# Patch spectra in a fused vision kernel: two real-valued transforms and three products in place of four transforms, two products and a sum

## The chip, the cores and the metric

The kernel runs on the 8 cores of one Trainium2 chip, each core with one image of the batch and no traffic between cores. The metric is the device time of the slowest core in microseconds (us), as a median over runs. Engine names: PE is TensorE (PEld its weight loads), DVE is VectorE, ACT is ScalarE, POOL is GpSimd, SP is SyncE (DMA issue). SBUF and PSUM are the on-chip memories; a bank is one of the eight PSUM banks of 512 f32 columns.

## The reference

Per image (48 channels, 64x64): a channel-attention layer, two patch-spectrum layers (L1, L2), and a recurrent scan layer (L3), with group norms between. What is changed is inside L1 and L2:

```python
hidden = conv1x1(x, w_hidden)                        # 288 channels
q, k, v = split(depthwise3x3(hidden), 3)             # 96 channels each
# reshape to 8x8 blocks of 64 values (a row of 64 pixels is a block as stored)
out = irfft2(rfft2(q_patch) * rfft2(k_patch))        # per channel and patch
normed = (out - mean_c) / sqrt(var_c + eps) * gamma + beta
y = conv1x1(v * normed, w_out) + b_out               # then added to x
```

The reshape takes the 64 consecutive values of an image row as one 8x8 patch. So the product of spectra is a circular convolution of q and k inside each group of 64 values, separately for each of 96 channels.

## The kernel before

**Layout.** In L1 and L2 the image is cut into 8 slabs of 8 rows; a slab is 512 pixels, four blocks of 128. For each block PE makes q, k and v together, with 128 pixels on the partitions and 288 columns (96 each): 9 matmul passes over shifted copies (`taps`, line 793) and 2 over `taps_c` (line 800). A block holds two patches of 64 pixels, so every transform is one 128x128 matrix with the same 64x64 matrix twice on its diagonal, applied to 4 x 96 = 384 columns a slab.

**Precision.** ACT saves q and k twice: `qk_hi`, rounded (line 1092), and `qk_now`, whole (1093), and v (1096). POOL forms the remainder `qk_lo` (556). A transform of a slab is then three rounded matmuls into one bank: upper matrix by `qk_hi`, upper by `qk_lo`, lower by `qk_hi` (819). The last half slab (`SECOND_HALF`) uses whole f32 matmuls instead (816), and so does the inverse transform (828). In the trace a whole f32 matmul is two PE instructions and a rounded one is one.

**Spectrum, before.** The transform used is cos+sin (a Hartley transform). `spectrum` makes four: q by cos+sin, q by cos-sin, k by cos, k by sin, each in its own bank of `ps_f`. ACT copies the first two to `xs` (`save_xs`, 1102). DVE multiplies twice and adds (`multiply` 1419, `add_products` 1425) into `zsum`. PE transforms that back with one matrix (`inverse`, 828). Then `stats` and `moments` (1430, 1436), `root` on ACT (1106), `scale_shift` (1442, 1444), `normalise` on ACT (1112), gains on POOL (566 to 574), `turn` (transposes on PE, 838), `save_yt` (1120), `split_yt` (1474), `project` (846, 849), `residual` (1480) and `new_stats` (1408).

**Order.** All engines run orders written out by hand, tied by counting semaphores. An item `i` is a slab 0 to 6, or `FIRST_HALF` (7) or `SECOND_HALF` (8) of the last slab: 9 items a layer. PE's order for slab `o`:

```python
run(conv, l, o, 0)               # also conv 1 here for o in (1, 2)
run(project, l, o - 3)
run(spectrum, l, o - 1)
if o not in (1, 2): run(conv, l, o, 1)
run(conv, l, o, 2)
if o != 1: run(inverse, l, o - 1)    # for o == 1 after conv 3
run(turn, l, o - 2)
if o == SLABS - 1: spectrum(l, FIRST_HALF)
run(conv, l, o, 3)
```

After slab 7 come project(5), inverse(7), spectrum(8), turn(6), inverse(8), project(6), turn(7), turn(8), project(7), project(8). DVE's order in a slab is residual(o-3), multiply and add_products(o-1), stage_pair (o of 1 or 3), new_stats(o-3), stats and moments(o-1), split_yt(o-2), scale_shift(o-1), stage(o+2). ACT's is normalise(o-2), save_qkv 0, save_xs(o-1), save_qkv 1 and 2, save_yt, root, save_qkv 3; for o of 1 and 2 save_qkv 0 and 1 stand before save_xs. POOL's is gain(o-2), low twice, and in L1 two steps of splitting the scan's weights.

**Constants.** The matrices are loaded by POOL's DMA queue during the attention layer: `raw_dft` (rounded by ACT into `dft`, 1071), `whole_dft`, and `eye_and_inverse` (523).

## Time and profile before

| what | value |
|---|---|
| median of 3 runs | 410.74 us (409.54 to 411.62) |
| the profiled execution | 409.87 us |
| its span on the slowest core (7) | 408.0 us, the eight cores 404.7 to 408.0 |
| attention, norms, up to the first spectrum of L1 | about 0 to 90.7 us |
| L1: first spectrum to the last statistics | about 90.7 to 166.5 us |
| L2: the same | about 185.4 to 261.2 us |
| scan L3 and output | about 262 to 408 us |

The span is what the trace covers; 1.9 us of the profiled time lie around it. Times in rows are us from the span's start. The stretches between L1 and L2 are the staging of the next layer's first slab.

### The profile page before, as it was taken

To read this page: it belongs to the slowest core of one execution; us is meant where nothing else is said; L and a number is where in the kernel's file an instruction comes from. 1 tells how busy PE (TensorE), PEld (TensorE's weight loads), DVE (VectorE), ACT (ScalarE), POOL (GpSimd) and SP (SyncE) were. 2 spreads that over 40 slices of the span, in tenths; PEclk is the share of its full clock that TensorE was granted. 3 is DMA by queue.
4 is the path that set the end of the run, shared out by engine and by line. 5 is a ranking of instruction groups with operands and counts; after the bars stand their busy time and mean duration, and the time that the engine had idled before them with its cause. 6 is when DMAs were issued, how large, how long until landed. Compare 5 with 4: busy or idle time off the path is not lost.

```text
span 408.0 us, 13559 instructions; the slowest of 8 cores (404.7 to 408.0 us)
## 1 busy us (share of the span) xinstructions
PE 362.9 (89%) x5058; PEld 336.3 (82%) x5058; DVE 279.3 (68%) x1281; ACT 195.4 (48%) x571; POOL 198.5 (49%) x415
## 2 busy tenths in 40 slices
PE   3579997569999998489999999499999989999996
PEld 3569993569899995378899998299999979999995
DVE  5856855797775648734566656767777766778775
ACT  3667536767755555535775555384124441111110
POOL 7111210245776666052655556355555545555774
PEclk9989999699999999599999999779999997999999
DMA  5878860252222000062222100000000000000011
GB/s 139 223 144 177 154 200 2 46 133 64 68 51 62 18 1 2 0 150 57 61 58 58 31 2 2 1 3 4 3 6 4 3 5 2 6 4 4 27 29 33
DMA packets 15604, 20.77 MB, mean 51 GB/s; under 512 B 8857, under 2 KB 9897, under 8 KB 15506
## 3 DMA queue, kind: packets, MB, share of 16 engines
q1 hardware_dynamic: 13376, 14.20, 14.9%
q0 software_dynamic: 1792, 5.35, 5.4%
q8 instruction: 40, 0.66, 0.7%
q10 hardware_dynamic: 370, 0.35, 0.4%
q14 instruction: 26, 0.21, 0.2%
HBM read 7.51 MB, written 0.79 MB: 20 GB/s over the span
## 4 chain that ended last, share of the span: by engine, by line
PE 73%; DVE 11%; DMA 6%; issue 3%; ACT 3%; POOL 3%; SPq 0%; DVEq 0%; POOLq 0%
PE bank L887 18%; PE bank L793 14%; PE bank L911 9%; PE bank L819 8%; PE bank L722 7%; PE bank L800 4%; PE bank L930 3%; DMA taps<-xh 3%; PE bank L828 3%; PE bank L846 2%; DMA x_rows<-in_x 2%; POOL below L642 2%; PE bank L682 2%; DMA taps_c<-taps 1%; PE bank L838 1%
## 5 line engine op out<-in xcount | busy, mean ns | idle before, releaser
L887 PE MATMUL bank<-fronts,w_part 112*128 112x32 bf16 x2280 | 116.5, 182 | 4.0 <-DVE fronts L1562 1.7
L642 POOL TENSOR_TENSOR below<-fronts 112x64 f32<-112x64 f32 x258 | 75.3, 292 | 64.0 <-DVE fronts L1591 55.4
L887 PEld LDWEIGHTS bank<-fronts,w_part 112*128 112x128 bf16 x2280 | 90.8, 98 | 7.4 <-issue 1.7
L911 PE MATMUL bank<-fronts,w_part 112*128 112x64 bf16 x1149 | 81.4, 199 | 0.0
L1591 DVE TENSOR_TENSOR fronts<-bank,below 112x32 f32<-112x32 f32 x508 | 75.8, 188 | 2.6 <-PE bank L887 2.1
L793 PE MATMUL bank<-w_conv,taps 128*128 128x288 f32 x504 | 77.1, 298 | 0.1
L793 PEld LDWEIGHTS bank<-w_conv,taps 128*128 128x128 f32 x504 | 70.4, 188 | 1.1 <-issue 0.6
L911 PEld LDWEIGHTS bank<-fronts,w_part 112*128 112x128 bf16 x1149 | 58.8, 99 | 0.0
L556 POOL TENSOR_TENSOR qk_lo<-qk_now,qk_hi 128x384 fp32r<-128x384 f32 x30 | 32.1, 1073 | 46.9 <-ACT v_ring L1096 39.7
L1092 ACT CAST qk_hi<-bank 128x192 fp32r<-128x192 f32 x60 | 20.2, 336 | 41.8 <-PE bank L800 36.1
L819 PE MATMUL bank<-qk_hi,dft 128*128 128x384 f32 (+1 forms) x128 | 34.7, 336 | 0.0
L930 PE MATMUL bank<-fronts,one_part 112*128 112x128 bf16 (+3 forms) x195 | 33.8, 228 | 0.4 <-DVE fronts L1591 0.2
L722 PE MATMUL bank<-w_att,taps 128*128 128x288 f32 x196 | 33.4, 315 | 0.0
L722 PEld LDWEIGHTS bank<-w_att,taps 128*128 128x128 f32 x196 | 28.2, 197 | 0.0
L800 PE MATMUL bank<-w_conv,taps_c 128*128 128x288 f32 x112 | 23.5, 297 | 2.4 <-DMA taps_c<-taps 2.4
L819 PEld LDWEIGHTS bank<-qk_hi,dft 128*128 128x128 f32 x128 | 23.1, 188 | 2.5 <-POOL qk_lo L556 2.5
L1430 DVE BATCH_NORM_STATS2 bank<-bank 128x6 f32<-128x96 f32 x64 | 12.4, 259 | 17.8 <-PE bank L828 17.8
L1187 ACT COPY cols_in<-bank 48x64 f32<-48x64 f32 (+1 forms) x66 | 15.4, 233 | 17.3 <-PE bank L930 16.0
L1093 ACT COPY qk_now<-bank 128x192 f32<-128x192 f32 x64 | 22.2, 346 | 1.6 <-PE bank L800 1.6
L1419 DVE TENSOR_TENSOR xs<-xs,bank 128x384 f32<-128x384 f32 (+1 forms) x18 | 9.1, 508 | 19.3 <-PE bank L819 16.5
L1112 ACT ACTIVATE z<-bank,ln_shift,ln_rstd 128x96 f32<-128x96 f32 x60 | 21.3, 449 | 1.7 <-DVE ln_shift L1444 1.7
L819 PE MATMUL bank<-qk_lo,dft 128*128 128x384 f32 (+1 forms) x64 | 21.2, 331 | 0.0
(196 smaller groups left out, 661.2 us busy)
## 6 DMA issues: line engine op xcount, KB each, us to landing
taps<-xm SPq DMA_DIRECT2D x19, 160.0 KB, 2.6
taps<-xh SPq DMA_DIRECT2D x31, 80.0 KB, 2.8
taps<-xm SPq DMA_DIRECT2D x21, 63.0 KB, 3.3
taps_c<-taps SPq DMA_DIRECT2D x30, 40.0 KB, 2.0
taps_c<-taps SPq DMA_DIRECT2D x30, 36.0 KB, 2.0
raw<-in_raw_small SPq DMA_DIRECT2D x1, 720.0 KB, 6.5
raw<-in_taps SPq DMA_DIRECT2D x1, 720.0 KB, 9.5
raw<-in_raw_small POOLq DMA_DIRECT2D x1, 720.0 KB, 7.4
```

The costliest lines, as they stand in the source:

```text
L556: pool.tensor_tensor(qk_lo[:, at, :], qk_now[:, at, :], qk_hi[:, o % 2, at, :].bitcast(F32), ALU.subtract).then_inc(lo_ready, 1)
L642: pool.tensor_tensor(below[0:SPAN, s % BELOWS, at:, :], fronts[0:SPAN, s, at:2, 1:1 + U], upper(s, at, 2 - at)[:, :, 1:1 + U], ALU.subtrac ...
L722: mm = pe.matmul(ps_att[b % QKV_BANKS][:, 0:6 * C], att_pixels(p, o % SLOTS, k), flat(w_att[:, p]), start=(p == 0), stop=(p == ATT_PASSES ...
L793: pe.matmul(ps_qkv[b % 2][:, 0:3 * CQ], pass_pixels(p, o % SLOTS, b), w_conv[l][:, p, :], start=(p == 0), stop=False)
L800: mm = pe.matmul(ps_qkv[b % 2][:, 0:3 * CQ], pass_pixels(p, o % SLOTS, b), w_conv[l][:, p, :], start=False, stop=(p == PASSES - 1))
L819: mm = pe.matmul(spectrum_out(i, n), dft[:, part, f, :], v[:, :, c0:c0 + CQ], start=(t == 0), stop=(t == 2))
L887: mm = pe.matmul(out, w_part[part][0:SPAN, 3 * way + du, :], front[:, :, du:du + U], start=first and du == 0, stop=last and du == 2, skip_ ...
L911: pe.matmul(rest_out(m, part, len(piece)), w_part[order][0:SPAN, 3 * rest_way(run_, m, part) + du, :], front[:, :, du:du + U], start=order ...
L930: mm = pe.matmul(ps_sum[i % 2][:, 0:k * U].rearrange("p (n u) -> p n u", u=U), one_part[0:SPAN, :], upper(first + LAG * part, part, k, ste ...
L1093: now = act.copy(qk_now[:, k, :], ps[:, 0:2 * CQ])
L1112: act.activation(z[:, slab_of(i) % 2, k, :], inverse_out(i)[:, k * CQ:(k + 1) * CQ], ACT.Identity, bias=ln_shift[:, k:k + 1], scale=ln_rst ...
L1591: dve.tensor_tensor(fronts[0:SPAN, m, part, 1:1 + U], ps[0:SPAN, at:at + U], below[0:SPAN, (m - LAG) % BELOWS, part - 1, :], ALU.add).then ...
```

## The change

The 64 real values of a patch have a spectrum in which frequency n and its mirror -n are conjugates. Four frequencies are their own mirror (real), the other 60 form 30 pairs. The change keeps one of each pair: the real parts of 30 pairs and two self-mirrored values in one half of the partitions, the imaginary parts of the 30 pairs and the other two self-mirrored values in the other half. That is 64 values for 64 pixels, 128 for the two patches of a block. The partition order is now (half, patch, 32).

- **Forward**: one matrix instead of four. `spectrum` makes one transform of q and one of k, into two banks that alternate between items (`ps_f[2*(i % 2) + n]`), so a spectrum waits only for the products of item i-2.
- **ACT**: one copy, of q, to `q_freq`.
- **DVE**: three products, no sum: `alike` = q times k on all 128 partitions (re*re and im*im), `crossed` = q of one half times k of the other half (re*im, im*re), as two products on 64 partitions each, whose inputs start at different partitions.
- **Inverse**: two whole f32 matmuls into one accumulation, one matrix for `alike`, one for `crossed`. The first starts on the first product, the second waits for all three.
- **Constants**: `raw_dft` 512 KB to 128 KB, `whole_dft` 256 KB to 64 KB, `eye_and_inverse` 128 KB to 192 KB; the two ACT roundings of `dft` go from 512 to 128 columns.
- The banks for the turned last halves swap (`turn_out`: `ps_f[2]` for item 7, `ps_f[0]` for item 8).

The orders of all engines are kept. The core of the diff:

```diff
+SELF, PAIRED, PRODUCTS = 4, 30, 3
         def spectrum_out(i, n):
-            if i < FIRST_HALF:
-                return ps_f[n][:, 0:BLOCKS * CQ]
-            return ps_f[2 * (i - FIRST_HALF) + n // 2][:, 256 * (n % 2):256 * (n % 2) + BLOCKS // 2 * CQ]
+            blk = blocks_of(i)
+            return ps_f[2 * (i % 2) + n][:, 0:(blk.stop - blk.start) * CQ]
...
         def turn_out(i):
-            return ps_out if i < FIRST_HALF else ps_f[2 * (i - FIRST_HALF)]
+            return ps_out if i < FIRST_HALF else ps_f[2 * (i % 2)]
...
             def spectrum(l, i):
-                wait(pe, prod_done, 2 * (earlier(i) + l * PIECES + 1))
-                wait(pe, sum_ready, earlier(i) + l * PIECES + 1)
+                wait(pe, prod_done, PRODUCTS * (i + l * PIECES - 1))
...
-                for n, (f, c0) in enumerate([(COS_SIN, 0), (COS_MINUS_SIN, 0), (COS, CQ), (SIN, CQ)]):
+                for n, c0 in enumerate((0, CQ)):
                     if i == SECOND_HALF:
-                        mm = pe.matmul(spectrum_out(i, n), whole_dft[:, f, :], qk_now[:, blk, c0:c0 + CQ], start=True, stop=True)
+                        mm = pe.matmul(spectrum_out(i, n), whole_dft[:, :], qk_now[:, blk, c0:c0 + CQ], start=True, stop=True)
                     else:
                         for t, (part, v) in enumerate([(0, hi), (0, lo), (1, hi)]):
-                            mm = pe.matmul(spectrum_out(i, n), dft[:, part, f, :], v[:, :, c0:c0 + CQ], start=(t == 0), stop=(t == 2))
+                            mm = pe.matmul(spectrum_out(i, n), dft[:, part, :], v[:, :, c0:c0 + CQ], start=(t == 0), stop=(t == 2))
                     mm.then_inc(f_done, 1)
...
             def inverse(l, i):
-                pe.wait_ge(sum_ready, i + l * PIECES + 1)
+                pe.wait_ge(prod_done, PRODUCTS * (i + l * PIECES) + 1)
...
-                pe.matmul(inverse_out(i)[:, span(i, CQ)], inverse_dft, flat(zsum[:, :, :])[:, span(i, CQ)], start=True, stop=True).then_inc(inv_done, 1)
+                pe.matmul(inverse_out(i)[:, span(i, CQ)], inverse_dft[0], alike[:, span(i, CQ)], start=True, stop=False)
+                pe.wait_ge(prod_done, PRODUCTS * (i + l * PIECES + 1))
+                pe.matmul(inverse_out(i)[:, span(i, CQ)], inverse_dft[1], crossed[:, span(i, CQ)], start=False, stop=True).then_inc(inv_done, 1)
...
-            def save_xs(l, i, j):
+            def save_xs(l, i):
                 m = i + l * PIECES
-                act.wait_ge(f_done, 4 * m + (j + 1 if i < FIRST_HALF else 2))
-                wait(act, sum_ready, earlier(i) + l * PIECES + 1)
-                act.copy(xs[:, j, span(i, CQ)], spectrum_out(i, j)).then_inc(xs_ready, 1)
+                act.wait_ge(f_done, 2 * m + 1)
+                wait(act, prod_done, PRODUCTS * (earlier(i) + l * PIECES + 1))
+                act.copy(q_freq[:, span(i, CQ)], spectrum_out(i, 0)).then_inc(xs_ready, 1)
...
-            def multiply(l, i, j):
-                m = i + l * PIECES
-                dve.wait_ge(xs_ready, 2 * m + j + 1)
-                dve.wait_ge(f_done, 4 * m + (3 + j if i < FIRST_HALF else 4))
-                at = xs[:, j, span(i, CQ)]
-                dve.tensor_tensor(spectrum_out(i, 3) if j else at, at, spectrum_out(i, 2 + j), ALU.mult).then_inc(prod_done, 1)
-
-            def add_products(l, i):
-                m = i + l * PIECES
-                dve.wait_ge(prod_done, 2 * m + 2)
+            def multiply(l, i):
+
+                m, at = i + l * PIECES, span(i, CQ)
+                k_freq = spectrum_out(i, 1)
+                dve.wait_ge(xs_ready, m + 1)
+                dve.wait_ge(f_done, 2 * m + 2)
                 wait(dve, inv_done, earlier(i) + l * PIECES + 1)
-                dve.scalar_tensor_tensor(out=flat(zsum[:, :, :])[:, span(i, CQ)], in0=xs[:, 0, span(i, CQ)], scalar=1.0, in1=spectrum_out(i, 3), op0=ALU.mult, op1=ALU.add).then_inc(sum_ready, 1)
+                dve.tensor_tensor(alike[:, at], q_freq[:, at], k_freq, ALU.mult).then_inc(prod_done, 1)
+                for own, other in ((slice(0, HALF), slice(HALF, 128)), (slice(HALF, 128), slice(0, HALF))):
+                    dve.tensor_tensor(crossed[own, at], q_freq[own, at], k_freq[other, :], ALU.mult).then_inc(prod_done, 1)
```

## Rows read from the trace of the kernel before

**Rows 1.** The page: busy us of each engine (share of the span), instructions.
```profile
PE 362.9 (89%) x5058; PEld 336.3 (82%) x5058; DVE 279.3 (68%) x1281; ACT 195.4 (48%) x571; POOL 198.5 (49%) x415
```

**Rows 2.** Engines by stretch: us, busy of each (instructions), PE's granted clock, DMA share.
```profile
90.00:166.50 76.50, 72.73 (x468) 65.16 (x468) 53.78 (x156) 46.15 (x155) 47.70 (x52) 0.99 0.16 36
184.60:261.20 76.60, 72.89 (x468) 65.38 (x468) 48.81 (x151) 46.26 (x155) 40.06 (x42) 1.00 0.15 35
24.00:60.00 36.00, 35.68 (x272) 35.50 (x273) 25.38 (x86) 22.28 (x51) 6.18 (x12) 0.95 0.76 173
```

**Rows 3.** Chain that ended last, from item 5 to item 6 of L1: start, us, what.
```profile
137.56 2.14 PE bank L819 x12
139.69 1.20 PE bank L793 x9
...
142.61 0.64 PE bank L828 x2
143.26 0.44 PE bank L838 x4
...
147.32 2.14 PE bank L819 x12
```

**Rows 4.** Groups by form: count, busy us, mean ns, idle before and releaser.
```profile
L1419 DVE TENSOR_TENSOR xs<-xs,bank 128x384 f32<-128x384 f32 x14 | 7.8, 554 | 18.5 <-PE bank L819 16.5 <-ACT xs L1102 1.9
...
L828 PE MATMUL bank<-zsum,eye_and_inverse 128*128 128x384 f32 x28 | 11.5, 492 | 0.3 <-DVE zsum L1425 0.2
```

**Rows 5.** Timeline of DVE in L2: sum of items 4 and 5, statistics of slabs 2 and 3.
```profile
225.26 0.55 DVE L1425 SCALAR_TENSOR_TENSOR zsum<-xs,bank 128x384 f32<-128x384 f32 x1
225.74 0.68 DVE L1408 BATCH_NORM_STATS2 x_stats<-x_rows 64x6 f32<-64x512 f32 x1
...
235.05 0.55 DVE L1425 SCALAR_TENSOR_TENSOR zsum<-xs,bank 128x384 f32<-128x384 f32 x1
235.63 0.69 DVE L1408 BATCH_NORM_STATS2 x_stats<-x_rows 64x6 f32<-64x512 f32 x1
```

**Rows 6.** Timeline: the residual of slab 2 and of slab 3.
```profile
127.67 0.74 DVE L1480 SCALAR_TENSOR_TENSOR x_rows<-bank,b_out,x_rows 64x512 f32<-64x512 f32 x1 [1.07 <-PE bank L846]
...
137.59 0.75 DVE L1480 SCALAR_TENSOR_TENSOR x_rows<-bank,b_out,x_rows 64x512 f32<-64x512 f32 x1 [0.29 <-PE bank L846]
```

**Rows 7.** Timeline of L2's start: inverse of item 0, then item 1.
```profile
190.28 0.81 PE L828 MATMUL bank<-zsum,eye_and_inverse 128*128 128x384 f32 x2
...
195.46 0.94 ACT L1102 COPY xs<-bank 128x384 f32<-128x384 f32 x2
...
196.06 0.56 DVE L1419 TENSOR_TENSOR xs<-xs,bank 128x384 f32<-128x384 f32 x1 [1.92 <-ACT xs L1102]
...
197.12 0.55 DVE L1425 SCALAR_TENSOR_TENSOR zsum<-xs,bank 128x384 f32<-128x384 f32 x1
...
197.73 0.91 PE L828 MATMUL bank<-zsum,eye_and_inverse 128*128 128x384 f32 x2
```

**Rows 8.** Timeline in L1, item 3: POOL's last product, the turn of it.
```profile
131.07 1.01 POOL L570 TENSOR_TENSOR z<-z,v_ring 128x384 f32<-128x384 f32 x1
...
133.33 0.60 PE L838 MATMUL bank<-eye_and_inverse,z 128*96 128x128 f32 x4
```

**Rows 9.** Timeline, end of L1: the last half's spectrum, turn, inverse and statistics.
```profile
157.15 1.57 PE L816 MATMUL bank<-qk_now,whole_dft 128*128 128x192 f32 x8
...
159.25 0.61 PE L838 MATMUL bank<-eye_and_inverse,z 128*96 128x128 f32 x4 [0.54 <-POOL z L574]
...
159.89 0.59 PE L828 MATMUL bank<-zsum,eye_and_inverse 128*128 128x192 f32 x2
...
160.14 0.69 DVE L1408 BATCH_NORM_STATS2 x_stats<-x_rows 64x6 f32<-64x512 f32 x1
...
160.75 0.41 DVE L1430 BATCH_NORM_STATS2 bank<-bank 128x6 f32<-128x96 f32 x2
```

**Rows 10.** Timeline at the end of attention: ACT's first work after the roundings.
```profile
67.33 0.59 ACT L1075 COPY x_rows<-bank 128x512 f32<-128x512 f32 x1 [2.38 <-DVE x_stats L1412]
```

More of the change, by code:

```diff
@@ L52 @@
 SUM = 4
-COS_SIN, COS_MINUS_SIN, COS, SIN = range(4)
+SELF, PAIRED, PRODUCTS = 4, 30, 3
 PASSES, TAPS, ATT_PASSES = 11, 9, 7
@@ L103, in build @@
         qk_lo = put("qk_lo", BLOCKS, 2 * CQ, dtype=F32R)
[L104 to L107 removed]
+        dft = put("dft", 2, 128, dtype=F32R)
+        eye_and_inverse = put("eye_and_inverse", 3, 128)
+        eye, inverse_dft = eye_and_inverse[:, 0, :], [eye_and_inverse[:, 1 + n, :] for n in range(2)]
+        q_freq, alike, crossed, z = put("q_freq", BLOCKS * CQ), put("alike", BLOCKS * CQ), put("crossed", BLOCKS * CQ), put("z", 2, BLOCKS, CQ)
         yt_hi, yt_lo = put("yt_hi", SLAB, dtype=F32R), put("yt_lo", SLAB, dtype=F32R)
@@ L1737, in _layout, with both @@
     cos, sin = np.cos(np.pi / 4 * turns), np.sin(np.pi / 4 * turns)
-    both = np.zeros((128, 5, 128), f)
-    for n, m in enumerate((cos + sin, cos - sin, cos, sin, (cos + sin) / 64)):
+    mirror = [8 * (-(n // 8) % 8) + -n % 8 for n in range(64)]
+    own = [n for n in range(64) if mirror[n] == n]
+    pairs = [n for n in range(64) if mirror[n] > n]
+    assert len(own) == SELF and len(pairs) == PAIRED
+    forward, alike, crossed = (np.zeros((64, 2, 32)) for _ in range(3))
+    for n, (real, imaginary) in enumerate([(k, k) for k in pairs] + [(own[0], own[2]), (own[1], own[3])]):
+        forward[:, 0, n] = cos[:, real]
+        forward[:, 1, n] = sin[:, imaginary] if n < PAIRED else cos[:, imaginary]
+        alike[:, 0, n] = cos[:, real] / (32 if n < PAIRED else 64)
+        alike[:, 1, n] = -cos[:, imaginary] / 32 if n < PAIRED else cos[:, imaginary] / 64
+        if n < PAIRED:
+            crossed[:, :, n] = sin[:, real, None] / 32
+    def both(m):
+        t = np.zeros((2, 64, 2, 2, 32), f)
         for r in range(2):
-            both[64 * r:64 * r + 64, n, 64 * r:64 * r + 64] = m
-    digits, exponent = np.frexp(both[:, 0:4])
+            t[r, :, :, r] = m
+        return t.reshape(128, 128)
+    whole = both(forward)
+    digits, exponent = np.frexp(whole)
     upper = np.ldexp(np.round(digits * 4096) / 4096, exponent).astype(f)
-    out["whole_dft"] = np.ascontiguousarray(both[:, 0:4])
-    out["dft"] = np.stack([upper, both[:, 0:4] - upper], 1)
-    out["eye_and_inverse"] = np.stack([np.eye(128, dtype=f), both[:, 4]], 1)
+    out["whole_dft"] = whole
+    out["dft"] = np.stack([upper, whole - upper], 1)
+    out["eye_and_inverse"] = np.stack([np.eye(128, dtype=f), both(alike).T, both(crossed).T], 1)
     return x, out
```

39 lines of the change are left out of this document (13 added, 26 removed).

## Prediction

> **What bounds the kernel now.** I read the page first: PE is busy 89% of the span, far ahead of the others [rows 1]. Then the engines by stretch, because only L1 and L2 contain the changed code. In each of the two stretches of 76.5 us PE is busy for 73, at a granted clock of 0.99 to 1.00, which is the 2.4 GHz level, while DVE, ACT and POOL have 40 to 54 us each [rows 2]. The reader should see that PE's queue sets the pace there, so that a matmul saved inside a slab is worth its time, until another engine's chain is met. Then the chain that ended last, for the price of PE's pieces. One slab runs from 137.56 to 147.32, 9.76 us, and nearly all of it is PE: the spectrum takes 2.14 us for its 12 matmuls, the inverse 0.64 us for its 2 instructions, the turn 0.44 [rows 3]. These chain durations are what a piece costs in the queue. The mean of one record overstates it, since matmuls overlap: 28 records of the inverse at 492 ns would be 13.8 us, where 11.5 are busy and 14 times 0.64 are 9.0 [rows 3, 4]. Last I looked for the places where PE waits on what the change touches: the second item of each layer and the end of each layer, told below.
>
> **The change on PE.** The spectrum keeps 6 of 12 matmuls of 384 columns: 2.14 x 6/12 = 1.07 us saved per whole slab. The inverse becomes two whole f32 matmuls where one was, at the same size: 0.64 us added [rows 3]. Net 0.43 us saved per whole slab. So more than half of what the forward side gives, the inverse takes back.
>
> **Ordinary items (0 and 2 to 6, twelve in all).** Is the gain kept? Call S the start of the spectrum. PE reaches the inverse at S + 5.05 now (137.56 to 142.61) [rows 3], so at S + 3.98 afterwards. What must be ready is: the transform of k, S + 1.07, plus the tail from issue to reader, for which I take 0.27 (the inverse takes 0.91 when PE starts it from a stop and 0.64 in the stream) [rows 3, 7], so S + 1.34. The one copy of q runs beside it: q is there at S + 0.54 + 0.27, and a copy takes 0.47 (two took 0.94) [rows 7], S + 1.28. So DVE can begin at about S + 1.35.
>
> The cost of three products comes from rows for shape and for spacing. A DVE product of 384 columns takes 0.55 us [rows 4]. An instruction on 64 partitions is not cheaper and one whose inputs start in different halves is not dearer: the residual reads PSUM in the lower half, and takes 0.74 us for slab 2 (x_rows in the lower half) and 0.75 for slab 3 (x_rows in the upper half) [rows 6]. But spacing differs. After the sum on all partitions, the statistics of the lower half start 0.48 us behind the sum's start (225.26 to 225.74), those of the upper half 0.58 (235.05 to 235.63), though the sum takes 0.55 both times [rows 5]. So a change of half costs the overlap, 0.1 us. The second product reads k in the upper half after one that read from 0, the third moves q, output and k: I take 0.58 for both. The triple then lasts 0.58 + 0.58 + 0.55 = 1.71 us; with 0.48 it would be 1.51. The Trainium skill, "VectorE: DVE Perf Modes", section "Two Vector instructions with no wait between them", states that an instruction whose input or output starts in another quadrant than the last one's in that memory is held until all earlier ones have finished; the trace agrees with 0.58 against 0.48, and by a triple without that hold the whole sum below would be a saving of 5.6 us instead of 5.2.
>
> Products are ready at S + 1.35 + 1.71 + 0.05 = S + 3.11, PE asks at S + 3.98 for the first and 0.64 later for the last. The cover is 0.9 us. Without it each crossed product would be worth its own 0.58. DVE had two products and a sum before and has three products now: its load is unchanged, ACT's falls by one copy a slab. The next place is the turn: POOL's last product ends at 132.08 and PE begins the turn at 133.33 [rows 8], 1.25 us of slack, of which the shorter slab takes 0.43. The wait of a spectrum for POOL's `qk_lo` goes back to the last convolution of the slab before, and what lies between is not touched. The looser bank wait (item i-2) buys nothing, since PE is two convolutions and an inverse behind the products anyway. Twelve items at 0.43 give 5.16 us.
>
> **Item 1 of each layer.** Here only one convolution lies between spectrum and inverse, and ACT first normalises and saves two blocks. In L2 the first product starts at 196.06, the sum at 197.12, and PE, which had run dry, starts the inverse at 197.73 [rows 7]. The first copy releases the first product, and the copy's start hangs on ACT's queue, not on PE, so the start of 196.06 stays relative to the inverse of item 0. Then 1.71 us of products and 0.05: the crossed ones are ready at 197.82, 0.09 later than the sum is used now. The first inverse matmul hides in the wait. So this item loses 0.09 where it could have won 0.43: 2 x -0.09 = -0.18. Bounds: +0.11 each with products 0.48 apart; with crossed products of double length (0.55 more each, for want of a row of this very form) -1.2 each.
>
> **End of each layer.** The halves save 0.66 and 0.72 us of PE forward, but the chain there is another. The turn of item 6 waits for POOL and starts at 159.25 [rows 9], which hangs on the inverse of item 6 through statistics, ACT and POOL, none of it changed. The last inverse stands behind that turn in PE's queue. The turn costs 0.44 [rows 3], so PE is free at 159.69. Two instructions of 192 columns last 0.59 [rows 9]; two more at 0.18 (the eight of L816: 1.57 less a tail of 0.3, over 7) make 0.95, to 160.64. The statistics of the last half start at 160.75 now, held by DVE's x_stats, which began at 160.14 and will begin earlier, as three half-size products end sooner than the last sum did [rows 9]. So the gain is 0.1, not the 0.4 on PE: twice, 0.2. Bounds 0 and 0.4 each.
>
> **At nothing.** The roundings of `dft` get shorter under cover: behind them ACT is idle for 2.38 us until it works on at 67.33 [rows 10]. On POOL's DMA queue the number of loads stays; 128 to 192 KB for `eye_and_inverse` and 576 KB less elsewhere lie in the attention stretch, where PE is busy 35.7 of 36 us although the DMA share is 0.76 [rows 2], so I see no gain from the lighter queue (bounds: 0 and 0.3 us, the idle there). The scan is not touched.
>
> **Sum.** 5.16 - 0.18 + 0.2 = 5.2 us. Against the profiled execution, 409.87 (span 408.0 and 1.9 around it), this is 404.7. The median of the three runs, 410.74, stands 0.87 above that execution, and from it the sum would be 405.5. I give the middle, 405.1, and the rivals' times stand on the same middle, 410.3.
>
> **Rivals.**
> 1. *The crossed products are dear.* If reading the other half doubles them to 1.1 us, ordinary items still pass (S + 3.11 + 1.1 = S + 4.2 against S + 4.62 for the last inverse matmul), item 1 loses 1.2 instead of 0.09 and each layer's end 0.4: 5.2 - 2.2 - 0.8 = 2.2 saved, 408.1. For it: no row has this exact form. Against it: the residual's 0.01. Chance 0.10.
> 2. *Slower: the same mechanism taken further.* Ordinary items stall from the point where a crossed product lasts over 0.55 + (4.62 - 3.11)/2 = 1.3 us, and the kernel gets slower than before from about 1.4. At four times, 2.2 us, each ordinary item stalls 1.8 us and item 1 3.4: 12 x 1.8 + 2 x 3.4 - 5.2 = 23 slower, 433. Chance 0.03.
> 3. *Another engine's chain takes over.* The slab shortens and PE waits for the turn's input or `qk_lo` instead. It decides where slack is under 0.43; shown is 1.25. With all of it gone in the ordinary items nothing is left of 5.16: 410.3, as before. For it: POOL, DVE and ACT have 60 to 70% of the stretch [rows 2] and orders written by hand. Chance 0.09.
> 4. *The clock.* If the granted clock in L1 and L2 fell to the 0.95 of the attention stretch [rows 2], 146 us of PE work would grow by 5%, 7.3 us, and the time would be 405.1 + 7.3 = 412.4. Against it: PE stays as dense as before. Chance 0.03.
> 5. *More than forecast.* Products 0.48 apart, the end of a layer at its upper bound, a little from the lighter queue: 5.2 + 0.4 + 0.6 + 0.3 = 6.5 saved, 403.8. Chance 0.08.
>
> **How the numbers follow.** The forecast holds 0.67. About 0.5% (2 us) is what a measurement of this kernel can tell from no change. Faster: 0.67 + 0.08 + 0.06 of rival 1 and 0.02 of rival 3 = 0.83; same: 0.04 + 0.07 = 0.11; slower: 0.06. The range goes from 402.6 (6.5 saved and the runs' own 1.2 us below the median) to 408.6 (rival 1, with 0.5 for the runs).
>
> **What would show it.** In the profile after: 6 matmuls of 384 columns in about 1.07 us and a four-instruction inverse in about 1.28 on the chain; slabs of 9.33 instead of 9.76 us; first product about 1.35 after the spectrum's start; products 0.58 apart at 0.55 each; in item 1 a PE wait for `crossed`, longer than the one for `zsum`; x_stats ahead of the last half's inverse, not behind it. Wrong would be: crossed products over 0.7 us, slab times that stay at 9.76 with a new wait at the turn or before the spectrum, or a clock under 0.97 in the layers.

## The result and the profile after

The changed kernel takes 405.94 us as a median of 4 runs (405.16 to 406.23), the kernel before beside it 410.61 (409.54 to 411.62): ratio 0.9895, 95% interval 0.9865 to 0.9924. The medians are 4.7 us apart where 5.2 were forecast, and the time is 405.9 where 405.1 was. The ratio is taken over the single runs and is not the quotient of the two medians; by it the saving is 4.3 us (3.1 to 5.5). Repeated, the same pair is 3.4 us apart (below). In a few executions the cores of one die take up to 20 us longer at a lower granted clock; they are left out of every time and ratio here. The traces show that one term of the sum, the gain of item 0 in L1, came out with the wrong sign: 0.76 us lost for 0.43 gained, which is almost a quarter of the forecast gain.

The page of the changed kernel (core 5, span 404.3) answers to [rows 1]: busy us, share, instructions. Under it the engines in L1 and L2, which answer to [rows 2].

```profile
PE 358.8 (89%) x4990; PEld 326.5 (81%) x4990; DVE 282.1 (70%) x1281; ACT 187.4 (46%) x553; POOL 198.5 (49%) x415
```

```profile
89.00:164.50 75.50, 69.96 (x434) 59.53 (x434) 56.70 (x158) 42.48 (x146) 47.75 (x53) 1.00 0.16 36
181.50:256.00 74.50, 69.80 (x434) 59.66 (x434) 48.65 (x149) 42.41 (x146) 40.79 (x43) 1.00 0.16 37
```

PE has 68 instructions and 4 us less, ACT 18 fewer, DVE the same number. The granted clock in both layers is 1.00, the 2.4 GHz level. But L1 takes 1 us more than L2, where before they were alike, and DVE is busy 56.7 us in L1, 3 us more than before (in 1 us less time).

The chain that ended last, through item 5 to item 6 of L1, answers to [rows 3] (start, us, what).

```profile
136.72 1.07 PE bank L817 x6
137.79 1.20 PE bank L792 x9
...
140.71 0.64 PE bank L826 x2
141.35 0.65 PE bank L828 x2
142.00 0.44 PE bank L838 x4
...
146.07 1.06 PE bank L817 x6
```

The slab lasts 9.35 us where it lasted 9.76. The timeline of the same item shows what the forecast left to cover:

```profile
136.55 0.35 PE L817 MATMUL bank<-qk_hi,dft 128*128 128x384 f32 x1
...
137.88 0.55 DVE L1418 TENSOR_TENSOR alike<-q_freq,bank 128x384 f32<-128x384 f32 x1 [0.38 <-PE bank L817]
...
138.47 1.14 DVE L1420 TENSOR_TENSOR crossed<-q_freq,bank 64x384 f32<-64x384 f32 x2
...
140.12 1.00 POOL L569 TENSOR_TENSOR z<-z,v_ring 128x384 f32<-128x384 f32 x1
...
140.55 0.81 PE L826 MATMUL bank<-alike,eye_and_inverse 128*128 128x384 f32 x2
...
141.84 0.60 PE L838 MATMUL bank<-eye_and_inverse,z 128*96 128x128 f32 x4
```

The products begin 1.33 us after the spectrum, end at 139.61, and PE comes for them at 140.55: 0.94 us of cover, and the turn still has 0.72 behind POOL's last product. The groups by form (mean ns), which answer to [rows 4], show that no product is dear:

```profile
L1420 DVE TENSOR_TENSOR crossed<-q_freq,bank 64x384 f32<-64x384 f32 x28 | 15.5, 553 | 0.9
L828 PE MATMUL bank<-crossed,eye_and_inverse 128*128 128x384 f32 x28 | 11.6, 497 | 0.8 <-DVE crossed L1420 0.8
L826 PE MATMUL bank<-alike,eye_and_inverse 128*128 128x384 f32 x28 | 11.6, 495 | 0.1
L1418 DVE TENSOR_TENSOR alike<-q_freq,bank 128x384 f32<-128x384 f32 x14 | 7.7, 554 | 14.1 <-ACT q_freq L1102 9.9 <-PE bank L817 4.2
```

Item 1 of L2, the chain (answers to [rows 7]):

```profile
193.83 0.55 DVE alike L1418
...
194.42 0.56 DVE crossed L1420
...
195.00 0.56 DVE crossed L1420
...
195.61 0.91 PE bank L828 x2
```

Three products, 0.59 and 0.58 apart, and PE waits for the last.

**Item by item.** To see where the time went I cut each layer at the start of `stats` (the four statistics of an item, one DVE group an item): from the first spectrum S to item 0's, then from item to item; medians over the eight cores, in us.

| stretch | S to 0 | 0 to 1 | 1 to 2 | 2 to 3 | 3 to 4 | 4 to 5 | 5 to 6 | S to 6 |
|---|---|---|---|---|---|---|---|---|
| L1 before | 5.90 | 7.64 | 9.78 | 9.78 | 9.93 | 9.78 | 9.74 | 62.55 |
| L1 after | 6.66 | 8.18 | 8.94 | 9.36 | 9.50 | 9.35 | 9.34 | 61.34 |
| L2 before | 5.91 | 7.56 | 9.79 | 9.78 | 9.92 | 9.78 | 9.78 | 62.52 |
| L2 after | 5.47 | 7.67 | 9.50 | 9.36 | 9.50 | 9.35 | 9.34 | 60.18 |

L2 gives 2.34 us, where the forecast has 6 x 0.43 - 0.09 = 2.49. L1 gives 1.21. Its slabs from item 3 on give 0.40 to 0.43 each, those of L2 0.42 to 0.44; its first three items together give -0.46 where L2's give 0.62. Item 0 of L1, an ordinary item to the forecast, comes 0.76 *later*. The next two stretches of L1 look odd but cost nothing: 8.18 + 8.94 is 17.12, and L2 has 7.67 + 9.50 = 17.17. There a fourth weight build stands in front of item 1's statistics and lasts 1.57 us instead of 0.86, which moves the cut between the two. So what L1 lacks against L2, 1.16 us, is item 0's. For the rest, again by medians over cores: end of L1 13.50 to 13.15, end of L2 13.50 to 13.53, and from the last norm of L2 to the end (the scan, which the change does not touch) 146.72 to 147.24.

This is the start of L1 in the kernel before (core 7) and then in the changed one (core 5), each with the first spectrum, DVE and POOL (other rows left out):

```profile
90.29 3.17 DVE L1358 SCALAR_TENSOR_TENSOR w_conv<-w_conv,first_consts,raw 128x864 fp32r<-128x864 f32 x3
90.51 0.34 PE L819 MATMUL bank<-qk_hi,dft 128*128 128x384 f32 x1
...
92.96 1.39 POOL L556 TENSOR_TENSOR qk_lo<-qk_now,qk_hi 128x384 fp32r<-128x384 f32 x1 [3.59 <-PE bank L819]
93.38 0.55 DVE L1419 TENSOR_TENSOR xs<-xs,bank 128x384 f32<-128x384 f32 x1
```

```profile
89.96 3.94 DVE L1355 SCALAR_TENSOR_TENSOR w_conv<-w_conv,first_consts,raw 128x864 fp32r<-128x864 f32 x3
90.17 0.34 PE L817 MATMUL bank<-qk_hi,dft 128*128 128x384 f32 x1
...
91.54 1.45 POOL L555 TENSOR_TENSOR qk_lo<-qk_now,qk_hi 128x384 fp32r<-128x384 f32 x1 [2.50 <-PE bank L817]
...
93.82 0.54 DVE L1418 TENSOR_TENSOR alike<-q_freq,bank 128x384 f32<-128x384 f32 x1
...
95.58 0.91 PE L828 MATMUL bank<-crossed,eye_and_inverse 128*128 128x384 f32 x2 [0.26 <-DVE crossed L1420]
```

Three weight builds for L2 (`build_combined(2, 0)` to `(2, 2)`, on DVE at the head of slab 1 of L1) stand in front of item 0's products; the fourth stands in slab 2. The order of DVE given at the top leaves all four out. POOL's `qk_lo` of slab 1 waits until item 0's spectrum has read the old one, and the shorter spectrum frees it earlier: 1.37 us after the spectrum's start instead of 2.45. There it runs into the builds: it waits for the second (1.45 us, alone 1.00), and the third waits for it. The three take 3.94 us instead of 3.17, and the third 1.88 instead of 1.11. So the first product starts at S + 3.65 instead of S + 2.87 (the cores: 3.62 to 4.09, before 2.87 to 3.33), and PE, which now asks earlier, has run dry.

### The profile page after: what moved, and what is told of

Its sections match the earlier page's. It is cut to its first block, busy times and chain, and to the rows that moved or that the text cites. A ratio compares the mean times of both kernels' runs of the same rounds, so it can differ in the third digit from the quotient of the medians.

```text
span 404.3 us, 13352 instructions; the slowest of 8 cores (401.5 to 404.3 us)
## 1 busy us (share of the span) xinstructions
PE 358.8 (89%) x4990; PEld 326.5 (81%) x4990; DVE 282.1 (70%) x1281; ACT 187.4 (46%) x553; POOL 198.5 (49%) x415
## 4 chain that ended last, share of the span: by engine, by line
PE 54%; DVE 15%; POOL 11%; issue 9%; DMA 5%; ACT 4%; POOLq 0%; SPq 0%; DVEq 0%
PE bank L792 12%; PE bank L887 11%; POOL below L641 9%; PE bank L721 7%; PE bank L911 5%; PE bank L817 3%; PE bank L799 3%; PE bank L828 2%; DMA taps<-xh 2%; PE bank L826 2%; DMA x_rows<-in_x 2%; PE bank L930 2%; PE bank L846 2%; PE bank L681 2%; PE bank L838 1%
## 5 line engine op out<-in xcount | busy, mean ns | idle before, releaser
L792 PE MATMUL bank<-w_conv,taps 128*128 128x288 f32 x504 | 77.3, 299 | 0.4 <-ACT v_ring L1096 0.2
L792 PEld LDWEIGHTS bank<-w_conv,taps 128*128 128x128 f32 x504 | 70.2, 188 | 2.0 <-ACT v_ring L1096 0.9
L770 PE MATMUL bank<-w_conv,taps 128*128 128x288 f32 x72 | 14.2, 376 | 7.5 <-DVE taps L1301 7.5
L799 PEld LDWEIGHTS bank<-w_conv,taps_c 128*128 128x128 f32 x112 | 17.7, 188 | 3.3 <-DMA taps_c<-taps 3.3
L770 PEld LDWEIGHTS bank<-w_conv,taps 128*128 128x128 f32 x72 | 13.8, 265 | 7.6 <-issue 7.6
L1195 ACT COPY cols_h<-bank 112x128 f32<-112x128 f32 (+1 forms) x16 | 4.2, 264 | 32.6 <-PE bank L930 32.6
```

What stands on the lines that cost most here:

```text
L770: pe.matmul(banks[k][:, 0:3 * CQ], pass_pixels(p, 0, k), w_conv[l][:, p, :], start=(p == 1), stop=False)
L792: pe.matmul(ps_qkv[b % 2][:, 0:3 * CQ], pass_pixels(p, o % SLOTS, b), w_conv[l][:, p, :], start=(p == 0), stop=False)
L799: mm = pe.matmul(ps_qkv[b % 2][:, 0:3 * CQ], pass_pixels(p, o % SLOTS, b), w_conv[l][:, p, :], start=False, stop=(p == PASSES - 1))
```

## The experiments

The second column is the median of a kernel's runs; ratios stand against the kernel before in the same call. The columns behind the ratio come from one profiled execution of each kernel, as the median of its cores: "L1" and "L2" are S to 6 of the table above, "first product" is from S.

| kernel | us | ratio, 95% interval | first product L1 | L1 | L2 | last stretch | span |
|---|---|---|---|---|---|---|---|
| before (profiled once) | 410.61 | 1 | 3.02 | 62.55 | 62.52 | 146.72 | 406.3 |
| changed | 405.94 | 0.9895 (0.9865 to 0.9924) | 3.87 | 61.34 | 60.18 | 147.24 | 402.2 |
| again | 405.66 | 0.9909 (0.9883 to 0.9936) | 3.77 | 61.26 | 60.18 | 147.09 | 402.0 |
| pool_held | 404.46 | 0.9885 (0.9866 to 0.9904) | 3.10 | 60.90 | 60.19 | 147.07 | 401.6 |
| builds_later | 404.80 | 0.9904 (0.9877 to 0.9930) | 1.62 | 60.81 | 60.17 | 147.01 | 401.7 |
| no_second_inverse | 398.33 | 0.9731 (0.9708 to 0.9754) | 3.69 | 58.71 | 55.44 | 146.97 | 395.1 |
| builds_in_gaps | 405.73 | 0.9905 (0.9885 to 0.9926) | 1.62 | 61.09 | 60.17 | 147.23 | 402.4 |
| gaps_copy_first | 405.20 | 0.9893 (0.9869 to 0.9918) | 1.62 | 60.51 | 59.59 | 147.07 | 400.6 |
| one_uncrossed | 405.49 | 0.9892 (0.9862 to 0.9922) | 3.88 | 60.29 | 59.51 | 148.17 | 402.6 |
| same_addresses | 405.70 | 0.9908 (0.9884 to 0.9933) | 3.88 | 61.34 | 60.17 | 147.17 | 402.3 |
| pool_held_copy_first | 403.58 | 0.9862 (0.9841 to 0.9884) | 3.10 | 60.34 | 59.60 | 147.12 | 400.8 |
| builds_later_copy_first | 403.00 | 0.9852 (0.9834 to 0.9869) | 1.62 | 59.86 | 59.60 | 146.99 | 400.0 |
| before_builds_later | 408.88 | 1.0004 (0.9983 to 1.0025) | 1.86 | 62.41 | 62.53 | 146.72 | 405.1 |
| before_inverse_twice | 418.62 | 1.0228 (1.0201 to 1.0255) | 3.10 | 67.02 | 67.04 | 146.38 | 414.5 |

The span is the median of the eight cores, so it is free of the one core that is slowest. The kernel before had 410.61 us in the first call and 409.04, 409.31 and 409.16 in the three others, which ran on three different chips, so runs of different calls are compared through their stretches and not by their times.

**again.** The changed kernel, no edit.

> The changed kernel once more, as the reference on this chip. 405.9 us, ratio to before 0.989. From the first spectrum matmul to the statistics of item 6: 61.2 to 61.5 us in L1, 60.2 in L2 (before: 62.55 and 62.5). If the 0.5 us by which the untouched scan was longer in the first profile (147.2 against 146.7 from the last norm to the end) is chance, it is gone or turned round here; if it belongs to the program, it is back.

It is 3.4 us faster here (405.66 against 409.04; by the ratio 3.7), and the stretches repeat within 0.15 us. The changed kernel shows 405.9 and 405.7; it is the kernel before that shows 410.6 in one call and 409.0 in the other.

**pool_held.** POOL waits for the third build before its `qk_lo` of slab 1:

```diff
                 pool.wait_ge(qkv_ready, BLOCKS * (o + l * SLABS) + 2 * j + 2)
+                if l == 0 and o == 1 and j == 0:
+                    pool.wait_ge(w_built[2], 3)
```

> The changed kernel with one wait more: in L1, POOL's first qk_lo of slab 1 waits until DVE has built three pieces of L2's weights. Theory A (the shorter spectrum releases POOL earlier, its product then overlaps DVE's weight build and stretches it from 3.2 to 3.9 us, so the first products of L1 come late): the build returns to 3.1 to 3.2 us, the first product of L1 starts about 3.0 instead of 3.65 to 4.1 us after the first spectrum matmul, L1's stretch falls from 61.2-61.5 to about 60.5, the kernel gains 0.7 to 0.9 us on the plain changed one. Rival B (L1's start is late only because three products with a change of half last 0.1 to 0.2 us longer): nothing changes, 61.2 to 61.5.

The first product is back at 3.10 (2.85 to 3.33), the figure of before. Cores 0 and 1 of this run, DVE and POOL:

```profile
87.61 3.17 DVE L1357 SCALAR_TENSOR_TENSOR w_conv<-w_conv,first_consts,raw 128x864 fp32r<-128x864 f32 x3
90.70 0.55 DVE L1420 TENSOR_TENSOR alike<-q_freq,bank 128x384 f32<-128x384 f32 x1
90.92 1.01 POOL L557 TENSOR_TENSOR qk_lo<-qk_now,qk_hi 128x384 fp32r<-128x384 f32 x1 [4.23 <-DVE w_conv L1357]
91.28 1.14 DVE L1422 TENSOR_TENSOR crossed<-q_freq,bank 64x384 f32<-64x384 f32 x2
92.32 1.00 POOL L557 TENSOR_TENSOR qk_lo<-qk_now,qk_hi 128x384 fp32r<-128x384 f32 x1 [0.39 <-ACT v_ring L1098]
92.45 1.55 DVE L1275 SCALAR_TENSOR_TENSOR xm<-xh,first_consts,xn 128x640 fp32r<-128x640 f32 x1
```

```profile
93.19 0.89 DVE L1275 SCALAR_TENSOR_TENSOR xm<-xh,first_consts,xn 128x640 fp32r<-128x640 f32 x1
...
93.47 1.47 POOL L557 TENSOR_TENSOR qk_lo<-qk_now,qk_hi 128x384 fp32r<-128x384 f32 x1 [0.80 <-ACT v_ring L1098]
```

The builds take 3.17 us again, so the lengthening was POOL's doing. The rows show more of it. POOL at 90.92 lies beside DVE products that read one operand from PSUM, and neither is longer. Two instructions that both read twice from SBUF hold each other up: on core 0 POOL is first, and DVE's `xm` lasts 1.55 us; on core 1 `xm` is first by 0.28, keeps its 0.89, and POOL lasts 1.47. That new meeting splits the cores: item 0's statistics come at 5.6 us on the odd cores and 6.5 on the even, and L1 takes 60.55 and 61.2. Half the cores got back 0.6 us of L1, the others 0.3, so that the median is 60.90 and not the 60.5 expected.

**builds_later** moves the builds out of item 0, **builds_in_gaps** to another place in the same slabs:

```diff
-                    if l == 0 and o == 1:
-                        build_combined(2, 0)
-                        build_combined(2, 1)
-                        build_combined(2, 2)
...
-                    if l == 0 and o == 2:
-                        build_combined(2, 3)
+                    if l == 0 and o in (2, 4, 5, 6):
+                        build_combined(2, (2, 4, 5, 6).index(o))
                     run(stats, l, o - 1)
```

In builds_in_gaps the added lines stand further down instead:

```diff
                     run(scale_shift, l, o - 1)
+                    if l == 0 and 2 <= o <= 5:
+                        build_combined(2, o - 2)
```

> The changed kernel with DVE's four weight builds for L2 taken from in front of L1's first products and spread over slabs 2, 4, 5 and 6. Theory A: the first product starts about 1.35 us after the spectrum, L1's stretch becomes that of L2, 60.2 us, and the kernel gains 1.0 to 1.3 us on the plain changed one: 404.7. Rival B: L1's stretch stays at 61.2 or more. Rival C (the builds only move the collision with POOL): they stall an inverse elsewhere, and the stretch stays over 60.8.

> The changed kernel with L2's four weight builds on DVE moved out of the front of L1's first products into slabs 2 to 5, behind scale_shift, where POOL computes little. Spread over slabs 2, 4, 5 and 6 in front of the statistics they left 60.8 us for L1's stretch, because one of them met POOL and held up an inverse. Theory A (all of L1's shortfall is weight builds and their collisions with POOL): L1's stretch becomes 60.2 us like L2's, 404.4 us in all. Rival E (L1 keeps 0.6 us for POOL's extra work there): it stays at 60.8.

Item 0 is now exactly that of L2: statistics at 5.47. Yet L1 stays at 60.8 and 61.1 where L2's 60.2 was to be had. The chain of builds_later, core 4:

```profile
99.33 1.87 DVE w_conv L1355
101.20 0.69 DVE bank L1425 x4
...
103.28 1.16 POOL qk_lo L555
104.49 1.32 PE bank L817 x6
```

and of builds_in_gaps, same core (a build of 1.11 us began at 103.86):

```profile
104.41 1.45 POOL qk_lo L555
...
105.90 1.32 PE bank L817 x6
```

In the first the build, itself stretched to 1.87, holds up the statistics, and through them ACT, POOL and PE (item 1 lasts 8.49 instead of 7.67; 8.49 and 8.94 together are 0.26 over L2's). The greater loss is in slab 5, where item 4 to 5 lasts 9.86 instead of 9.35. There POOL's last product meets the third build and takes 2.19 us instead of 1.00, and PE waits for it at the turn (core 4):

```profile
126.72 2.19 POOL L569 TENSOR_TENSOR z<-z,v_ring 128x384 f32<-128x384 f32 x1
126.96 1.09 DVE L1355 SCALAR_TENSOR_TENSOR w_conv<-w_conv,first_consts,raw 128x864 fp32r<-128x864 f32 x1
...
129.06 0.61 PE L838 MATMUL bank<-eye_and_inverse,z 128*96 128x128 f32 x4 [0.34 <-POOL z L569]
```

In the second the items are right at the start (5.47, 7.67) but slabs 2 to 4 last 9.73, 9.81 and 9.73 instead of 9.50, 9.36 and 9.50: POOL's `qk_lo`, 1.00 us alone, takes 1.45 beside the build, and PE stands still for it. So my belief that a build behind `scale_shift` costs nothing fell. In these two kernels a build costs L1 0.2 to 0.5 us where it meets POOL at the wrong moment.

**before_builds_later.** The builds_later edit on the kernel before.

> The kernel before with the four weight builds for the second layer in slabs 2, 4, 5 and 6, as in the changed kernel with the builds later (first layer 60.8 there). Theory A (what the change lacked in the first layer is only item 0's wait for the builds): with the builds out of item 0 on both sides the change is worth the forecast 2.5 us in the first layer, so this one takes 60.8 + 2.5 = 63.3 us there, 0.7 more than before's 62.55, because a build in slab 2 holds back the statistics here too. Theory B (GpSimd's chain bounds the shortened slabs beside the builds, and the longer slabs of before hide it): first layer 62.0 to 62.6 here, and the change is worth 1.2 to 1.8 with the builds later. Second layer 62.5 in both. Last stretch of the program: 146.7 if the layout of before makes it shorter, 147.0 to 147.3 if not.

There the move is worth next to nothing: first product at 1.86 instead of 3.02, but item 0's statistics stay at 5.89, L1 is 62.41 (62.55), and the time is the same (1.0004). Before, PE asked for item 0's sum at S + 5.05, and the builds lay under that cover. With the builds later on both sides the change is worth 62.41 - 60.81 = 1.6 us in L1, theory B's number (1.2 to 1.8); theory A's 2.5 fell here. So the builds in front of item 0 were not all of it: a slab 0.43 us shorter has less room for the same instructions of DVE and POOL, in L1 where both have extra work.

**no_second_inverse** leaves out the second inverse matmul of the changed kernel; **before_inverse_twice** adds a second one to the kernel before:

```diff
-                pe.matmul(inverse_out(i)[:, span(i, CQ)], inverse_dft[0], alike[:, span(i, CQ)], start=True, stop=False)
-                pe.wait_ge(prod_done, PRODUCTS * (i + l * PIECES + 1))
-                pe.matmul(inverse_out(i)[:, span(i, CQ)], inverse_dft[1], crossed[:, span(i, CQ)], start=False, stop=True).then_inc(inv_done, 1)
+                pe.matmul(inverse_out(i)[:, span(i, CQ)], inverse_dft[0], alike[:, span(i, CQ)], start=True, stop=True).then_inc(inv_done, 1)
```

```diff
-                pe.matmul(inverse_out(i)[:, span(i, CQ)], inverse_dft, flat(zsum[:, :, :])[:, span(i, CQ)], start=True, stop=True).then_inc(inv_done, 1)
+                pe.matmul(inverse_out(i)[:, span(i, CQ)], inverse_dft, flat(zsum[:, :, :])[:, span(i, CQ)], start=True, stop=False)
+                pe.matmul(inverse_out(i)[:, span(i, CQ)], inverse_dft, flat(zsum[:, :, :])[:, span(i, CQ)], start=False, stop=True).then_inc(inv_done, 1)
```

> The changed kernel without the second inverse matmul: the imaginary part of the product is left out of the result, its products are still made. The price of the second matmul by the sum is 0.64 us for each of 12 ordinary slabs, and in item 1 of each layer and item 0 of L1 the wait for the crossed products goes too (about 1.2 us each). Theory A (PE sets the pace, chains of the others have slack): L2's stretch 60.2 - 6 x 0.64 - 1.2 = 55.2 us, about 11 us less in all, 395. Rival D (another engine's chain takes over once a slab is 0.64 shorter still): under 0.3 us a slab, about 401.

> The kernel before with each inverse transform done twice into the same sum (the second product with the same operand added), so its output is not the reference's. Theory A (TensorE bounds the slab, a second inverse is 0.64 us in each of 14 and, at the first slabs, only 0.3 to 0.6 of them show): second layer's stretch 62.5 + 6 x 0.64 + 0.5 = 66.8 us, first layer's the same 66.8, span about 415.0, some +8.6 us. Theory B (part of a matmul on this path is hidden by waits in the first layer): first layer under 66, second 66.8. And the last stretch of the program, the scan and what follows, which no edit touches: if it comes out at 146.7 as in the one profile of before, the 0.4 us more in all the changed kernels is theirs; if it comes out at 147.0 to 147.3 it is chance or how the time since the start falls.

Added to the kernel before, the second inverse costs 67.02 - 62.55 = 4.47 us in L1 and 4.52 in L2: seven times 0.64, in every item, the first two too (theory A expected less there). Its slab on the chain, L2, core 1:

```profile
208.11 2.16 PE bank L819 x12
...
213.20 0.65 PE bank L828 x2
213.85 0.65 PE bank L829 x2
214.49 0.44 PE bank L839 x4
```

Taken from the changed kernel it gives 60.18 - 55.44 = 4.74 in L2 (0.65 in an ordinary slab), but only 2.6 in L1, and 7.3 in the time where 11 were expected. The price of the matmul is what the forecast said; L1 can't give it all back. Its first two items give almost nothing (6.55 and 8.18 instead of 6.66 and 8.18), as PE waits there for DVE, which has the builds, and from item 2 to 3 nothing (9.37 and 9.36), as the turn then waits for POOL's last product `z`. That is how near L1 stands to another engine's chain.

**one_uncrossed** makes `crossed` as one product on 128 partitions, without crossing the halves:

```diff
-                for own, other in ((slice(0, HALF), slice(HALF, 128)), (slice(HALF, 128), slice(0, HALF))):
-                    dve.tensor_tensor(crossed[own, at], q_freq[own, at], k_freq[other, :], ALU.mult).then_inc(prod_done, 1)
+                dve.tensor_tensor(crossed[:, at], q_freq[:, at], k_freq, ALU.mult).then_inc(prod_done, 1)
```

> The changed kernel with one crossed product on 128 partitions, in which no half is exchanged, in place of two on 64: the exchange of halves is left out, so the result is a different one. Two DVE instructions a piece instead of three. By the sum the third product costs nothing in ordinary slabs (0.9 us of cover) and 0.58 us where DVE sets the pace: item 1 of each layer and item 0 of L1. So L2's stretch 59.6 instead of 60.2, L1's 60.0 instead of 61.2 to 61.5, 404.0 in all. Rival F (DVE's load sets the pace everywhere): 0.58 us in each of 14 items, 398.

Item 1 of L2 in this run:

```profile
193.50 0.55 DVE L1418 TENSOR_TENSOR alike<-q_freq,bank 128x384 f32<-128x384 f32 x1 [1.92 <-ACT q_freq L1102]
193.97 0.55 DVE L1419 TENSOR_TENSOR crossed<-q_freq,bank 128x384 f32<-128x384 f32 x1
```

The second product starts 0.47 us after the first; crossed it started 0.59 after (193.83 to 194.42 above), at the same duration. That is the held overlap of about 0.1 us that the forecast took from [rows 5], now on the instruction in question. The Trainium skill, "VectorE: DVE Perf Modes", section "Two Vector instructions with no wait between them", states that an instruction whose input or output starts in another quadrant than the last one's in that memory starts only when all earlier ones have finished; the trace agrees, with 0.59 against 0.47. The price of splitting and crossing is one extra 0.58 us, paid only where it isn't hidden: item 1 falls from 7.67 to 7.14, the layers by 0.67 and 1.05 (L2 and L1), and the slabs from item 2 on not at all (9.35).

One more stretch gets shorter, item 1 to 2 of L2, from 9.50 to 9.35. These are DVE's copy of `taps`, POOL's second `qk_lo` of slab 2 and PE's wait for it, in the changed kernel (core 5) and then in this run (core 1):

```profile
199.07 0.48 DVE L1286 CAST taps<-taps 128x630 fp32r<-128x630 f32 x1
199.21 1.21 POOL L555 TENSOR_TENSOR qk_lo<-qk_now,qk_hi 128x384 fp32r<-128x384 f32 x1 [2.75 <-ACT v_ring L1096]
...
200.48 0.19 PEld L817 LDWEIGHTS bank<-qk_hi,dft 128*128 128x128 f32 x1 [0.40 <-POOL qk_lo L555]
```

```profile
198.37 1.06 POOL L555 TENSOR_TENSOR qk_lo<-qk_now,qk_hi 128x384 fp32r<-128x384 f32 x1 [2.24 <-ACT v_ring L1096]
...
199.47 0.19 PEld L817 LDWEIGHTS bank<-qk_hi,dft 128*128 128x128 f32 x1 [0.23 <-POOL qk_lo L555]
```

With three products DVE's second copy of `taps`, 0.48 us, lies 0.34 us beside `qk_lo` instead of 0.19; `qk_lo` is longer by that, on all eight cores, and the next spectrum takes 1.22 us on the chain instead of 1.07.

The total did not follow: the last stretch of the program, the same instructions as ever, took 148.17 us, and the execution had a mean clock of 0.939 to 0.949 over the cores, where the others have 147.0 to 147.2 and about 0.951. This run feeds other values into the scan. But its three executions that were not profiled have 0.941 to 0.956 and median cores 0.7 to 0.9 us shorter, so at least part of it belongs to the one execution. Whether the values do the rest was not separated.

**same_addresses** pads the constants, so that every tensor behind them lies where it lay before:

```diff
+        put("pad_dft", 640)
         eye_and_inverse = put("eye_and_inverse", 3, 128)
...
+        place("pad_raw", 768)
...
+        place("pad_whole", 384)
```

> The changed kernel with unused buffers of the size saved by the smaller matrices, so that all later buffers lie in SBUF where they lay before. The untouched scan, from the last norm to the end, was 147.1 to 147.2 us (median core) in every profile of the changed kernel and 146.7 before. Theory G (the address of the scan's buffers makes the 0.4): back to 146.7. Rival: it stays at 147.1, and the reason is the program around it or chance in the one profile of before.

The last stretch stays at 147.17; addresses don't explain the 0.5 us there. The kernel before and the two built on it have 146.72, 146.72 and 146.38, the eleven with the change 146.97 to 148.17. So in these profiles it goes with the change. About 0.2 of the 0.5 is PE's busy time, the rest waits spread over the scan. The granted clock of that stretch, median core, orders the same way: 0.947 in before_inverse_twice, 0.941 in the kernel before and before_builds_later, about 0.940 in ten of the eleven with the change, 0.937 in one_uncrossed. What moves the clock was not tested, and the cause stays open.

**gaps_copy_first**, **pool_held_copy_first**, **builds_later_copy_first** put `save_xs` of slab 2 ahead of ACT's second save, so that `q_freq` of item 1 is there earlier, on top of the three edits above:

```diff
-                    if o in (1, 2):
+                    if o == 1:
                         run(save_qkv, l, o, 1)
                     run(save_xs, l, o - 1)
...
-                    if o not in (1, 2):
+                    if o != 1:
                         run(save_qkv, l, o, 1)
```

> The same with ACT's copy of q in slab 2 ahead of the save of that slab's second block. Theory (item 1's products start late because of ACT's queue, not of PE or DVE): the first product of item 1 starts about 0.45 us earlier, both stretches fall to about 59.7 us, and the kernel gains 0.9 us on builds_in_gaps: 403.5. Rival: the later save of the block holds up PE's third or fourth block of slab 2, and the stretches stay at 60.2.

> The changed kernel with two edits that do not touch each other: GpSimd waits for the third weight build before its low part of q and k in slab 1 of the first layer, and ScalarE copies q before its second save in slab 2 of each layer. If the two losses are separate (theory A: the last weight build beside GpSimd's low part in the first layer, a late copy of q in item 1 of both layers), their gains add up: first layer's stretch 60.9 - 0.58 = 60.3 us in place of 61.3, second layer's 59.6 in place of 60.2, the span about 401.0 (402.1 - 1.0 - 0.6 is 400.5, and the instruction of VectorE that then meets GpSimd takes back up to 0.5), 404.3 in time, and it is the fastest run. If item 1 of the first layer is then held by something else (theory B: GpSimd's statistics), the first layer stays at 60.9 and the span at 401.0 to 401.3.

> The changed kernel with the four weight builds for the second layer spread over slabs 2, 4, 5 and 6 and the copy of q ahead of the second save. Theory A (the build in slab 2 holds the statistics of slab 2 and so the low part and the third spectrum, by its own 1.87 us): the copy of q comes 0.58 earlier, the build too, and the first layer falls from 60.8 to 60.2, the second to 59.6; span about 400.5. Theory B (with the builds there GpSimd's chain of low part, weight and gain is what bounds the first layer): first layer stays at 60.8, second 59.6, span 401.1.

L2 falls by 0.58 us in all three, to 59.6, as item 1 was bound by ACT's copy. The time of gaps_copy_first falls by 0.5 us only, where 0.9 were expected: its median core is 1.8 us shorter (400.6), its slowest core 0.1 longer (403.8). L1 falls by 0.58 and 0.56 in the first two and by 0.95 in the third, in which the build of slab 2 also lasts 1.50 us instead of 1.87. Its 59.86 is still 0.26 over L2, and the stretch from item 4 to 5 is the one that is longer (9.86 instead of 9.35). It is the fastest kernel that leaves nothing out: 403.0 us, 1.5% under the kernel before (ratio 0.9852, 0.9834 to 0.9869), its four runs within 0.3 us. Its median core is 2.2 us shorter than the changed kernel's (400.0 against 402.2).

## Why the prediction was nearly right, and where it was not

- **The matmul counts.** Spectrum 2.14 to 1.07, inverse plus 0.64: shown by the chain (1.07, 0.64, 0.65) and by both experiments on the inverse. The net of 0.43 per whole slab is 0.40 to 0.44 in the stretches from item 2 on, of both layers.
- **The products.** First product at S + 1.33 (forecast 1.35), 0.55 each, 0.58 to 0.59 apart, 0.94 us of cover (0.87). Rivals 1 and 2 are out: a crossed product on 64 partitions is 553 ns, a straight one on 128 is 554. The slack at the turn came out at 0.72, where 1.25 less 0.43 is 0.82.
- **Item 1.** In L2 it loses 0.11 (forecast 0.09), and PE waits for `crossed` as said. The stretch behind it gave 0.29 instead of 0.43: POOL's `qk_lo` there is held up by DVE's copy of `taps`, 1.21 us instead of 1.06, and without the third product it isn't (one_uncrossed). The forecast says of that wait that "what lies between is not touched"; it is, as a later DVE moves its own work against POOL's.
- **The step that failed** is "Ordinary items (0 and 2 to 6, twelve in all)", for item 0 of L1. I counted it as ordinary with products "at about S + 1.35". There DVE has three weight builds in front, and before the change the products already started at S + 2.87 to 3.33, hidden only because PE asked at S + 5.05. After it they would be ready at about S + 4.8 even unstretched (3.02 and 1.76 for the products), PE asks at S + 3.98 and 4.62, and the shorter spectrum sends POOL into the builds for another 0.8. So item 0 loses 0.76 where the term had 0.43 of gain: 1.19 us, of L1's shortfall of 1.28. pool_held shows the part of the collision: without it the first product is at S + 3.10 again and L1 gets 0.44 back at the median (0.6 on half the cores). before_builds_later shows that the cover had been worth everything before; builds_later and builds_in_gaps show that moving the builds does not bring it all back. I had argued rival 3 (another engine's chain) from the steady slabs only, where 0.72 of slack at the turn remained. It came true at the start of L1, through DVE's products and not by the turn or `qk_lo` that it names; those two are the waits of builds_later and builds_in_gaps.
- **End of each layer.** `x_stats` was forecast ahead of the last half's inverse. In L2 it starts together with it (250.26, the inverse's two matmuls at 250.25 and 250.57) and is done before the statistics (251.10), where before it had started 0.25 behind and held them up. But L2's end is no shorter (13.50, 13.53): POOL's last product and DVE's `z` (L1460, 0.84 us instead of 0.67) now meet. L1's is 0.35 shorter. The sum is 0.3, the forecast 0.2, with another split than the forecast's; that the two agree is chance.
- **The scan "is not touched"**: its instructions are not, its time is 0.3 to 0.5 longer (open).
- **The sum.** Terms as measured: 1.21 + 2.34 + 0.35 - 0.03 - 0.5 = 3.4 us, against 5.2. The two profiled executions differ by 3.6; the median core by 4.1, 0.45 of it ahead of L1, which lies within the scatter of all kernels there; the measured medians by 4.7, by 3.4 with again, and by 3.6 with same_addresses. The saving was forecast too large by 1.8 us against the terms. That 405.1 came within 0.8 us of the measured 405.9 is in part luck: it was counted from 410.3, and the kernel before has 409.0 to 409.3 in the three other calls.
- **Clock.** 1.00 in both layers; rival 4 is out. Rival 5 is out too: the products are 0.58 apart, the ends gave 0.3, and nothing shows from the lighter queue, as S lies at 87.7 to 88.4 in all kernels, changed or not.

## What to carry to other kernels

Multiply a steady saving only by the items in which the trace shows the same neighbours; look at item 0 and 1 of each layer by name, and list what its other engines do there. A shorter piece on the bound engine uncovers what had been free: before the change three weight builds cost nothing, after it L1 stands 1.2 us behind L2, and moving them brings back no more than half. And when a transfer or a subtraction is released earlier, ask which instruction of another engine it will now lie beside.

## What the runs showed of the hardware

- **DVE and POOL exclude each other when both read two operands from SBUF.** The one that waits ends when the other has ended, plus its own time less 0.1 to 0.2 us: a weight build 1.88 us instead of 1.11, `xm` 1.55 instead of 0.89, POOL's `qk_lo` 1.45 instead of 1.00. Most often it is the one that starts second; not always, as in slab 5 of builds_later POOL's row begins 0.24 us ahead of a build, and it is POOL that waits (2.19 for 1.00). DVE's copies of `taps`, which read one operand from SBUF, take part too: 1.31 us instead of 0.48 behind a `qk_lo`, and `qk_lo` 1.21 instead of 1.00 behind a copy. With one operand in PSUM DVE's products keep 0.55 beside POOL. The Trainium skill, "SBUF — State Buffer", section "Who interferes with whom", says that a DVE instruction with two SBUF inputs contends with a GpSimd instruction that reads SBUF, that the ports they share are an exclusive lock, and that the order of issue decides who is blocked; the rows of pool_held, cores 0 (1.55) and 1 (1.47), agree in both orders. By the order in which the rows begin, the pair in slab 5 of builds_later does not.
- **Half the partitions saves nothing**: 553 ns for 64 x 384 against 554 for 128 x 384. Reading the other half of the partitions costs nothing in duration and about 0.1 us in spacing.
- **The unchanged scan** took 146.4 to 148.2 us over the kernels, 147.0 to 147.2 for most, without a difference in its instructions or, by same_addresses, its layout; its granted clock went from 0.947 to 0.937 in the same order.
